# Row scales by way of DRAM in place of normalised tiles turned on TensorE, in a fused vision-tower layer

### What is the reference?

```python
h = patches @ W.T + b + pos                       # 768 -> 256, 196 tokens per image
y = layernorm(h)                                   # (y - mean) / sqrt(var + 1e-5), no scale or shift
a = softmax(causal(y @ qk @ y.T / 16)) @ y @ ov    # within one image
h = h + a
y = layernorm(h)
prev = y moved by one token, zero at the first
xr, xk = mu_r * y + (1 - mu_r) * prev, mu_k * y + (1 - mu_k) * prev
h = h + sigmoid(xr @ W_r.T) * (relu(xk @ W_k.T) ** 2 @ W_v.T)
```

### Which lines change?

Each layer norm loses its turned, normalised tile. Per-token 1/std is computed as before with tokens on partitions. It is then stored to a line of DRAM (98 partitions, 16 bytes each; for the second norm 32 bytes, as the shift -mean/std goes with it) and loaded back as a row that is the same on all 128 partitions. In the first norm VectorE multiplies the h that already lies in the channel layout by this row; the mean is taken out beforehand, by centring the weights qk and ov once. In the second norm TensorE turns h2 itself to channels, ScalarE keeps a copy of it, and VectorE scales and shifts it in place in PSUM. The difference of neighbouring tokens is gone: ScalarE makes (1 - mu) * prev and VectorE adds mu * y to it. The square is ScalarE's, the last addition is GpSimd's and takes place in the channel layout, and the output is stored by channel, 128 partitions of 392 x 2 numbers, so the gated result is not turned back. The load of the next pair's pixels is issued by ScalarE, patH, patL and hT are doubled, the four PSUM tiles have new users, and the order of calls on each engine is new. The pipeline now has 37 steps (-1 to 35) where it had 35 (0 to 34), its feed-forward part lies one or two steps later, and the added transposes of `WARM` are left only in the prologue.

```diff
-UNROLL = 2
-PEELED = 5
+FIRST, PEELED, UNROLL = -1, 5, 2
 LOOPED = (STEPS - 2 - PEELED) // UNROLL * UNROLL
-LAST = 3
+LAST = STEPS + 3
+WARM = 28
...
+        lineX = nc.dram_tensor("lineX", (2, PAIR), F32, kind="Internal").ap()
+        lineY = nc.dram_tensor("lineY", (2, 2 * PAIR), F32, kind="Internal").ap()
...
+            def line_x(a):
+
+                if a.exists():
+                    k = a.side()
+                    sp.wait_ge(s_rstd["X"], a.times(1, 1))
+                    sp.dma_start(lineX[k].rearrange("(n t) -> n t", n=TT), rstdX[:]).then_inc(s_line["X"][k], 16)
+
+            def row_x(a):
+
+                if a.exists():
+                    k = a.side()
+                    sp.wait_ge(s_line["X"][k], a.times(8, 16 - 8 * k))
+                    sp.dma_start(rowX[:], lineX[k].partition_broadcast(128)).then_inc(s_row["X"][k], 16)
+
+            def line_y(a):
+
+                if a.exists():
+                    k = a.side()
+                    sp.wait_ge(s_shift, a.times(1, 1))
+                    sp.dma_start(lineY[k].rearrange("(n t) -> n t", n=TT), rstdY_shift[:].rearrange("p j t -> p (j t)")
+                                 ).then_inc(s_line["Y"][k], 16)
+
+            def row_of_y(a):
+
+                if a.exists():
+                    k = a.side()
+                    sp.wait_ge(s_line["Y"][k], a.times(8, 16 - 8 * k))
+                    sp.dma_start(rowY[k][:], lineY[k].partition_broadcast(128)).then_inc(s_row["Y"][k], 16)
+
+            def store(a):
+                if a.exists():
+                    k = a.side()
+                    sp.wait_ge(s_sum, a.times(DC, DC))
+                    dst = out[bass.ds(pair_number(a), 1)].rearrange("w p c t -> p (w c) t")
+                    sp.dma_start(dst, gate[:]).then_inc(s_out[k], 16)
...
+            def step(s):
+                line_y(s + -2)
+                line_x(s + 1)
+                row_of_y(s + -2)
+                row_x(s + 1)
+                store(s + -4)
...
-            def rstd_of(v, a):
-
-                pool.wait_ge(s_var[v], a.times(1, 1))
-                pool.tensor_tensor(rstd[v][:], var_eps[v][:], minus_half[:], ALU.pow).then_inc(s_rstd[v], 1)
-                pool.wait_ge(s_rstd[v], a.times(1, 1))
-                pool.wait_ge(s_parts[v], a.times(5, 5))
-                pool.tensor_tensor(shift[v][:], neg_mean[v][:], rstd[v][:], ALU.mult).then_inc(s_shift[v], 1)
...
+            def rstd_x(a):
+                if a.exists():
+                    pool.wait_ge(s_var["X"], a.times(1, 1))
+                    if due(a.times(1)):
+                        pool.wait_ge(s_xn, a.times(DC))
+                        pool.wait_ge(s_line["X"][(a.off - 1) % 2], (a + -1).times(8, 16 - 8 * ((a.off - 1) % 2)))
+                    pool.tensor_tensor(rstdX[:], var_eps["X"][:], minus_half[:], ALU.pow).then_inc(s_rstd["X"], 1)
+
+            def rstd_y(a):
+                if a.exists():
+                    pool.wait_ge(s_var["Y"], a.times(1, 1))
+                    if due(a.times(DC, -DC)):
+                        pool.wait_ge(s_x2b, a.times(DC, -DC))
+                    if due(a.times(1)):
+                        pool.wait_ge(s_line["Y"][(a.off - 1) % 2], (a + -1).times(8, 16 - 8 * ((a.off - 1) % 2)))
+                    rstd, shift = rstdY_shift[:, 0, :], rstdY_shift[:, 1, :]
+                    pool.tensor_tensor(rstd, var_eps["Y"][:], minus_half[:], ALU.pow).then_inc(s_rstd["Y"], 1)
+                    pool.wait_ge(s_rstd["Y"], a.times(1, 1))
+                    pool.tensor_tensor(shift, neg_mean[:], rstd, ALU.mult).then_inc(s_shift, 1)
...
+            def result(a, c):
+                if a.exists():
+                    pool.wait_ge(s_gated, a.times(DC, c + 1))
+                    pool.tensor_tensor(gate[:, c, :], gate[:, c, :], h2T[a.side()][:, c, :], ALU.add
+                                       ).then_inc(s_sum, 1)
...
-            def normed(v, a, src, dst):
-
-                act.wait_ge(s_shift[v], a.times(1, 1))
-                for t in (0, 1):
-                    act.activation(dst[:, t, :], src[:, t, :], ACT.Identity,
-                                   bias=shift[v][:, t:t + 1], scale=rstd[v][:, t:t + 1]).then_inc(s_norm[v], 1)
...
+            def h2T_copy(a, c):
+                if a.exists():
+                    if due(a.times(DC, c - 3)):
+                        act.wait_ge(s_sum, a.times(DC, c - 3))
+                    act.wait_ge(s_y2, a.times(DC, c + 1))
+                    copy(by_image(h2T[a.side()][:, c, :]), shifted(c)[:, :, 1:T + 1]).then_inc(s_h2T, 1)
+
+            def previous(a, c, rest, o, s_mixed, s_done):
+
+                if a.exists():
+                    if due(a.times(DC, c - 1)):
+                        act.wait_ge(s_mixed, a.times(DC, c - 1))
+                    act.wait_ge(s_x2b, a.times(DC, c + 1))
+                    act.activation(by_image(o[:, c, :]), shifted(c)[:, :, 0:T], ACT.Copy, scale=rest[:, c:c + 1]
+                                   ).then_inc(s_done, 1)
+
+            def previous_r(a, c):
+                if a.exists():
+                    act.wait_ge(s_xk, a.times(DC, c + 1))
+                    previous(a, c, rest_r, prev_r, s_xr, s_pr)
+
+            def previous_k(a, c):
+                previous(a, c, rest_k, prev_k, s_xk, s_pk)
...
+            def square(a, c):
+                if a.exists():
+                    act.wait_ge(s_relu, a.times(DC, c + 1))
+                    act.activation(kk[:, c, :], kk[:, c, :], ACT.Square).then_inc(s_kk, 1)
...
-            def normed(v, a, src, dst):
-
-                dve.wait_ge(s_shift[v], a.times(1, 1))
-                for t in (2, 3):
-                    dve.tensor_scalar(dst[:, t, :], src[:, t, :], rstd[v][:, t:t + 1], shift[v][:, t:t + 1],
-                                      ALU.mult, ALU.add).then_inc(s_norm_dve[v], 1)
...
+            def xn(a, c):
+
+                if a.exists():
+                    k = a.side()
+                    dve.wait_ge(s_row["X"][k], a.times(8, 16 - 8 * k))
+                    freed(dve, (a + -1, s_ptl, 2, c + 1), (a + -1, s_vl, 2, c + 1), (a, s_h, 2, c + 1),
+                               (a + -1, s_xnl, DC, c + 1))
+                    dve.tensor_tensor(by_block(psB[:, c, 0:PAIR]), by_block(hT[k][:, c, :]),
+                                      rowX[:].rearrange("p (n t) -> p t n", t=4), ALU.mult).then_inc(s_xn, 1)
...
+            def x2_scaled(a, c):
+                if a.exists():
+                    k = a.side()
+                    dve.wait_ge(s_row["Y"][k], a.times(8, 16 - 8 * k))
+                    dve.wait_ge(s_h2T, a.times(DC, c + 1))
+                    tokens = by_image_block(shifted(c)[:, :, 1:T + 1])
+                    dve.tensor_tensor(tokens, tokens, row_y(a, 0), ALU.mult).then_inc(s_x2a, 1)
+
+            def x2_shifted(a, c):
+                if a.exists():
+                    dve.wait_ge(s_x2a, a.times(DC, c + 1))
+                    tokens = by_image_block(shifted(c)[:, :, 1:T + 1])
+                    dve.tensor_tensor(tokens, tokens, row_y(a, 1), ALU.add).then_inc(s_x2b, 1)
+
+            def mixed(a, c, mu, prev, o, s_prev, s_low, s_done):
+                if a.exists():
+                    if due(a.times(DC, c - 1)):
+                        dve.wait_ge(s_low, a.times(DC, c - 1))
+                    dve.wait_ge(s_prev, a.times(DC, c + 1))
+                    dve.scalar_tensor_tensor(by_image(o[:, c, :]), shifted(c)[:, :, 1:T + 1], mu[:, c:c + 1],
+                                             by_image(prev[:, c, :]), ALU.mult, ALU.add).then_inc(s_done, 1)
...
-                        two = slice(2 * j, 2 * j + 2)
-                        dve.wait_ge(s_y5, w.times(2, j + 1))
-                        dve.scalar_tensor_tensor(res[(k - 3) % 2][:, two, :],
-                                                 psY[0:TT, j, :].rearrange("p (t d) -> p t d", t=2), 0.5,
-                                                 h2[(k - 3) % 2][:, two, :], ALU.mult, ALU.add).then_inc(s_sum, 1)
...
-                        dve.tensor_tensor(kk[:, c, :], psY[:, c, 0:PAIR], kk[:, c, :], ALU.mult).then_inc(s_kk, 1)
...
-                        dve.tensor_tensor(dif[:, c, :].rearrange("p (i t) -> p i t", i=2),
-                                          x2T[:, c, :, 1:T + 1], x2T[:, c, :, 0:T], ALU.subtract).then_inc(s_dif, 1)
...
+            def centre(n):
+
+                dve.wait_ge(s_w[n], 16)
+                dve.wait_ge(s_mean, 2)
+                for c in range(DC):
+                    mm = dve.tensor_tensor(raw[n][:, c, :], raw[n][:, c, :], psA[:, 1, n * D:(n + 1) * D], ALU.subtract)
+                    if n == 1 and c == DC - 1:
+                        mm.then_inc(s_cen, 1)
...
+                x2_scaled(s + -3, 0)
+                turned_low(s + -1, 0)
+                x2_shifted(s + -3, 0)
+                turned_low(s + -1, 1)
+                x2_scaled(s + -3, 1)
+                if s.off == 0:
+                    for n in range(2):
```

(232 more changed lines are left out.)

822 lines of the change are left out of this document (366 added, 456 removed).

### What does the profiler show before the change?

How to read it: one execution, slowest core, us unless ns; L and a number is a source line. 1 busy time by engine, 2 the same in 40 slices (tenths; PEclk the granted TensorE clock), 3 DMA queues, 4 the chain that set the end, 5 groups by cost and what they waited for, 6 DMA issues and landing times.

```text
span 876.1 us, 17904 instructions
## 1 busy us (share of the span) xinstructions
PE 856.1 (98%) x6162; PEld 837.7 (96%) x6162; DVE 699.1 (80%) x1968; ACT 547.6 (63%) x1257; POOL 349.3 (40%) x355
## 2 busy tenths in 40 slices
PE   7799999999999999999999999999999999999997
PEld 7789999999999999999999999999999999999897
DVE  4477788788888888888788878878888888887875
ACT  5456666765666766666676665676566676666642
POOL 2133444444344444344444344444434444534331
PEclk9999999999999999999999999999999999999999
DMA  7100222210222210122211122221022221110001
GB/s 261 56 17 41 74 74 76 74 49 26 73 73 73 73 55 23 69 73 73 73 63 36 48 73 73 73 73 55 18 73 73 73 73 55 25 68 20 19 19 38
DMA packets 19643, 53.84 MB, mean 61 GB/s; under 512 B 1696, under 2 KB 14240, under 8 KB 15648
## 3 DMA queue, kind: packets, MB, share of 16 engines
q1 hardware_dynamic: 18464, 51.39, 17.2%
q10 hardware_dynamic: 1152, 2.10, 0.7%
HBM read 40.64 MB, written 12.85 MB: 61 GB/s over the span
## 4 chain that ended last, share of the span: by engine, by line
PE 94%; ACT 2%; issue 1%; POOL 1%; DVE 1%; DMA 1%; DVEq 0%; ACTq 0%; POOLq 0%
PE psY L645 8%; PE psZ L645 8%; PE psY L647 8%; PE psY L646 8%; PE psZ L646 7%; PE psZ L647 7%; PE psW L645 6%; PE psW L647 6%; PE psW L646 6%; PE psX L645 5%; PE psX L646 5%; PE psX L647 5%; PE psY L686 3%; PE psX L686 3%; PE psY L678 3%; PE psX L678 2%
## 5 line engine op out<-in xcount | busy, mean ns | idle before, releaser
L645 PE MATMUL psZ<-patH,WpH 128*128 128x392 f32 x384 | 135.3, 352 | 3.2 <-DVE patL L452 2.6
L646 PE MATMUL psZ<-patL,WpH 128*128 128x392 f32 x384 | 131.4, 342 | 0.0
L647 PE MATMUL psZ<-patH,WpL 128*128 128x392 f32 x384 | 130.9, 341 | 0.0
L269 POOL TENSOR_TENSOR patL<-pix,patH 128x784 fp32r<-128x784 f32 x32 | 67.3, 2102 | 149.1 <-ACT patH L311 149.1
L281 POOL TENSOR_TENSOR xrL<-xr,xrH 128x392 fp32r<-128x392 f32 x64 | 80.1, 1272 | 98.5 <-ACT xrH L311 98.5
L452 DVE TENSOR_TENSOR patL<-pix,patH 128x784 fp32r<-128x784 f32 x64 | 101.4, 1585 | 20.4 <-ACT patH L311 20.3
L328 ACT ACTIVATE xn<-h,shiftX,rstdX 98x256 f32<-98x256 f32 x64 | 35.0, 595 | 96.0 <-POOL shiftX L278 96.0
L281 POOL TENSOR_TENSOR kkL<-kk,kkH 128x392 fp32r<-128x392 f32 x60 | 60.7, 1033 | 57.2 <-ACT kkH L311 57.2
L645 PEld LDWEIGHTS psZ<-patH,WpH 128*128 128x128 f32 x384 | 72.3, 188 | 4.8 <-issue 3.5
L311 ACT ACTIVATE patH<-pix 128x784 fp32r<-128x784 f32 x96 | 75.5, 858 | 0.0
L275 POOL TENSOR_TENSOR rstdY<-var_epsY,minus_half 98x4 f32<-98x4 f32 x32 | 32.2, 1007 | 104.4 <-DVE var_epsY L480 104.4
(11 more groups left out here) (130 smaller groups left out, 2858.0 us busy)
## 6 DMA issues: line engine op xcount, KB each, us to landing
pix<-in_x SPq DMA_DIRECT2D x31, 1176.0 KB, 5.1
out<-res SPq DMA_DIRECT2D x32, 392.0 KB
pix<-in_x SPq DMA_DIRECT2D x3, 392.0 KB, 6.0
raw_p<-in_L_tok_W ACTq DMA_DIRECT2D x3, 256.0 KB, 5.4
raw_qk<-in_L_attn_qk ACTq DMA_DIRECT2D x1, 256.0 KB, 6.3
raw_ov<-in_L_attn_ov ACTq DMA_DIRECT2D x1, 256.0 KB, 6.4
raw_Wr<-in_L_ffn_W_r ACTq DMA_DIRECT2D x1, 256.0 KB, 6.6
raw_Wk<-in_L_ffn_W_k ACTq DMA_DIRECT2D x1, 256.0 KB, 6.8
```

Source lines behind the costliest of these rows:

```text
L269: pool.tensor_tensor(patL[:, 2:4, :], pix[k % 2][:, 2:4, :], patH[:, 2:4, :].bitcast(F32), ALU.subtract).then_inc(s_zl_pool, 1)
L645: pe.matmul(o, lh, rh, start=first, stop=False)
L646: pe.matmul(o, lh, rl, start=False, stop=False)
L647: return pe.matmul(o, ll, rh, start=False, stop=last)
```

### How long did it take before?

| what | value |
|---|---|
| time, median of 3 | 877.6 us |
| the profiled execution's own time | 877.85 us |
| its span | 876.1 us |
| TensorE matmul busy | 856.1 us, 98%, 6162 instructions |
| VectorE busy | 699.1 us, 80%, 1968 instructions |
| ScalarE busy | 547.6 us, 63%, 1257 instructions |
| GpSimd busy | 349.3 us, 40%, 355 instructions |
| mean granted clock of TensorE | 0.997 |
| bytes moved | 53.84 MB, 61 GB/s |
| chain that ended last | TensorE 94% of the span |

### Did it help?

The edit saved 6.5% of the run time.

The kernel after takes 821.06 us (median of 4 runs, 819.91 to 821.17), where the kernel before took 877.62 us in runs beside it. The ratio is 0.9349, with a 95% interval of 0.9333 to 0.9365.

What follows compares the result with a forecast made beforehand. The prediction took TensorE to bound the kernel: 877.6 - 45.4 = 832.2 us from the turns taken off it, plus 5 us of waiting and 6 us for the ends, gave 843 us, with a range from 826 to 864 us.

Steps and rivals of the forecast that it cites:

- the waits: On TensorE, behind VectorE's chain from the turned exponentials to the next turn of h: 0.15 us a step, 5 us in all.
- the ends: First and last pairs' DRAM round trips, and a pipeline longer at its ends and no longer kept warm: 6 us added.
- the price of the turns: On TensorE: gated result's turn 0.80 us, normalised h's 0.62 us a step; 45.4 us less over 32 steps.
- TensorE bounds the kernel: In the loop: TensorE is busy in all of the 400 us, and a step takes 26.03 us.
- a step can fall by the turns' 1.42 us: In the loop: with two of four turns of large tiles off TensorE, a step falls to 24.61 us.
- strongest rival: VectorE's wide-stride passes cost much more than 560 ns, or its psB chain stalls TensorE: 902 us; slower at all, chance 0.05.
- the forecast 19.5 to 21 us: VectorE's busy time per step after the change, estimated from 21.6 us before and under the step's 24.61 us.
- the trips through DRAM stay hidden: The round trips through DRAM have most of a step and stay hidden, except for the first pair and the last.

### Why was the prediction wrong, though the direction was right?

The main cause: the change took 1.58 us of turns (transposes of tiles by TensorE) a step off TensorE, and the same change put the calls in an order in which no wait ate them up. TensorE's step fell from 25.98 to 24.26 us, 32 x 1.725 = 55.2 us of the 56.6. Neither half does it by itself. With both turns left out of the kernel before (that of the gated result and that of the first norm's tile) and the old order of calls kept it took 870.45 us, a gain of 7.2 us. With the new order kept and as many turns added to it as the change had taken out, 16 a step of the same sizes, it took 864.83 us, a gain of 12.8 us. And with only the wait taken out of the old order (VectorE's second subtraction for the pixels cut from 784 columns to 8) and both turns kept, it took 873.62 us, a gain of 4.6 us.

The forecast was 843 us with a range from 826 to 864 us. Three of its terms failed, all in the same direction: the waits, the ends and the price of the turns. Behind them stands the premise that TensorE bounds the kernel.

"TensorE bounds the kernel." By 0.13 us a step it didn't. The loop was set by a ring, a chain of work that goes once through the engines in every step and that the next step waits for: from the turn of h over ScalarE's copies of the pixels, VectorE's subtraction, the statistics of both norms and GpSimd's 1/std to the turn of the second norm. Leaving out the first norm's turn alone left the step at 25.98 us. Cutting one VectorE operation on the ring, with both turns out, brought 26.3 us without touching TensorE. A busy share of 100% hid this. So the step of the forecast that says that a step can fall by the turns' 1.42 us holds only with the new order; in the old one the step fell by 0.20 us (25.98 to 25.78). The forecast gave the new order no price. That the turns' time came off in full was luck as far as the forecast goes.

The price of the turns was forecast as 1.42 us a step, 0.80 + 0.62 us, each from the group's start to the next product's start. That leaves out what a group passes on: the product behind it starts its second pass 0.08 us late. The turn of the gated result stood behind that of h and cost as much as eight turns with more turns behind them, 0.87 us, and the first norm's turn cost 0.62 + 0.08 = 0.70 us. TensorE's own work, the step less its waits, is 25.85 us with the turns and 24.27 us without them in the old order, 1.58 us apart. That is 50.6 us instead of 45.4 us.

The waits were forecast at +5 us. The waiting went down: the 0.13 us a step that stood ahead of a turn is gone, 4.3 us, and TensorE waits nowhere in the new loop. This term is off by 9.3 us, the largest miss. By the starts of TensorE's products none in the new loop is late, so no ring there is longer than its 24.26 us. Which part of the new order undid the ring is argued from the timeline, not tested. The statistics of the first norm no longer stand behind the subtraction of the pixels, 1/std goes by a row that arrives 9 us early, and VectorE's subtraction takes 0.97 us, as it no longer meets GpSimd's. All other differences in TensorE's work come to 0.01 us a step, 0.3 us (24.27 to 24.26).

The ends were forecast at +6 us and came out at -1.4 us. TensorE's idle time did rise, from 876.1 - 856.1 = 20.0 us to 818.1 - 792.1 = 26.0 us, nearly all at the ends. But the span before also held 118 warming transposes more, by their rows about 14 us of TensorE's time, that had counted as work. The granted clock was a little lower without them: 0.93 in the first 50 us (0.97 before) and 0.96 in the last 50 us (0.98 before).

The sum: 45.4 - 5 - 6 = 34.4 us of gain forecast, 50.6 + 4.3 + 0.3 + 1.4 = 56.6 us measured.

The forecast named as its strongest rival that VectorE's passes over strided rows cost much more than 560 ns and make TensorE wait. The first half came true: they cost 867 to 945 ns, 2.1 us a step more. It had no effect on the time, as VectorE still had 3 us of a step to itself and TensorE waited for none of them. VectorE came to 21.2 us a step, just above the forecast 19.5 to 21 us. The forecast that the trips through DRAM stay hidden held in the loop.

### What carries over to other kernels?

Read the distance of matmul starts, and compare each with the same product elsewhere: busy time by modelled ends said 100% over a wait of 0.13 us in every step, and showed 0.16 us of one of 0.41 us. Before you credit time taken off the busiest engine, ask which ring runs once per step through all engines, and how much longer than the engine's own work it is; if it is as long, shortening the engine brings nothing until the order is changed too. A test is cheap: cut one operation of another engine on the suspected ring to a few columns, and see whether the step follows.

### What did the runs show of the hardware?

VectorE was shut out for the rest of a whole GpSimd operation when both read SBUF. VectorE's subtraction of 784 columns took 0.97 us alone and 2.25 us when GpSimd's had begun 0.7 us earlier. Cut to 8 columns it still took 1.26 us (1.43 us with both turns kept) and ended about 0.03 us after GpSimd's. The Trainium skill, "SBUF — State Buffer", section "SBUF: two separate sides", calls the shared pair of ports an exclusive lock held for the whole instruction, taken by a GpSimd operation or by a VectorE operation in a 2-port mode or, against one of GpSimd that reads SBUF, with two SBUF inputs. The trace agrees with it. An operation with one SBUF input, `tensor_scalar_mul` on float32, was shut out just as long (1.26 us), which fits the 2-port mode; no row shows the mode.

VectorE's passes over the broadcast rows took 867 ns where consecutive numbers lie 16 bytes apart (rowX), and 938 to 945 ns where they lie 32 bytes apart (rowY, where the other operand is read from PSUM as well), beside 560 ns for a contiguous operand of as many columns. The Trainium skill, "SBUF — State Buffer", section "Door 1: The DMA port swizzle", says that SBUF is read in lines of 16 bytes and that each access to another line pays a penalty. The direction agrees; no run here separates the stride from the place of the operands.

From start to start a turn of 128 columns took 0.109 us and one of 98 columns 0.084 us, in groups of four and of eight alike. Only the last of a group looks cheap: the product behind it starts 0.028 us later, but its second pass comes 0.08 us late (0.26 us after the first instead of 0.18 us). Four turns of 128 columns took 0.354 us to the product's start, so 0.43 us in all; eight took 0.79 us, so 0.87 us.
